# Splitting six experts' up weights during the last shared chunk, over stored residuals

### Which function is being tuned?

```python
def _swiglu(x, w1, w2, w3):
    return jax.nn.silu(x @ w1) * (x @ w2) @ w3
...
shared_out = jnp.sum(jax.vmap(lambda w1, w2, w3: _swiglu(x, w1, w2, w3))(shared_w1, shared_w2, shared_w3), axis=0)
scores = jax.nn.sigmoid(x @ router_w)
_, top_idx = jax.lax.top_k(scores + expert_bias, K)        # K = 2 of E = 16 experts
...
def body(acc, ws):
    w1, w2, w3, g = ws
    return (acc + _swiglu(xf, w1, w2, w3) * g[:, None], None)
routed_out, _ = jax.lax.scan(body, jnp.zeros_like(xf), (routed_w1, routed_w2, routed_w3, gf))
...
x = x + jnp.tanh(g_ffn[0]) * (shared_out + routed_out)
```

### Which lines change?

- `shared_w` now stands behind `x_sb`, and `w12_hi` begins at `x_sb`: the high parts of experts 0 to 7 lie on the residuals of chunks 0 to 7, those of 8 to 13 on the shared weights, those of 14 and 15 on the shared weights' high parts. `homes` and two of the `ys` buffers move from `x_sb` to `shared_hi`.
- Experts 0 to 5 are split in the steps 2 to 7 of the last shared chunk, after the stores of chunks 0 to 5 have landed. Expert 6 waits for the store of chunk 6, expert 7, the last of all, for that of chunk 7.
- The weights that share their place with the scattered rows, loaded late, are now those of the last two experts. The store of chunk 6 is issued behind them, no longer behind the end of the last chunk.
- The transfer of `homes` is issued ahead of the store of chunk 7 and no longer waits for it.
- Four small stores (`ticks`) raise each `ys_stored` by 16 first, so that tiles 1 to 5 can read their wait from the table too.

```diff
-        w12_hi = over("shared_w", 0, "w12_hi", [P, E, KC, 2 * RH], F32R)
+        w12_hi = over("x_sb", 0, "w12_hi", [P, E, KC, 2 * RH], F32R)
...
-        split_order = up_only + [e for e in range(E) if e not in up_only]
+        PRE = NCH - 2
+        up_words, down_words = KC * 2 * SH // expert_words, HT * D // expert_words
+        up_only = [e for e in range(NCH, E) if not up_words <= e - NCH < up_words + down_words]
+        split_order = list(range(NCH - 1)) + up_only + [e for e in range(NCH, E) if e not in up_only] + [NCH - 1]
...
@ SyncE
-                load_w12(slice(EARLY, E))
+                load_w12(slice(0, E - EARLY), w12_loaded)
...
-                load_w12(slice(0, EARLY))
-                sp.wait_ge(h_done, HT * NCH)
+                load_w12(slice(E - EARLY, E), w12_late_loaded)
                 store_base(NCH - 2)
...
                 sp.wait_ge(h_done, NCH * HT)
                 load_w3(slice(LATE, E))
-                store_base(NCH - 1)
-                sp.wait_ge(base_stored, 16 * NCH)
                 sp.dma_start(homes[:], slot_home.rearrange("(t p) o -> p t o", p=P), allow_slow_non_contiguous=True
                              ).then_inc(homes_loaded, 16)
+                store_base(NCH - 1)
...
@ GpSimd, store_tile(t, i)
-                    first = isinstance(t, int) and t < YS + 2
-                    if not first:
-                        prior = pool.value_load(tile_wait[0:1, bass.ds(t, 1)], min_val=16, max_val=16 * (TILES // YS))
+                    if not isinstance(t, int) or t >= 1:
+                        prior = pool.value_load(tile_wait[0:1, bass.ds(t, 1)], min_val=16, max_val=16 * (TILES // YS) + 16)
                     pool.wait_ge(home_ready, t + 1)
                     pool.wait_ge(ys_ready, t + 1)
-                    if first and t >= 1:
-                        pool.wait_ge(ys_stored[(t - 1) % YS], 16 * ((t - 1) // YS + 1))
-                    if not first:
-                        pool.wait_ge(ys_stored[(i - 2) % YS], (t - 2 - (i - 2) % YS) * (16 // YS) + 16)
+                    if not isinstance(t, int) or t >= 2:
+                        pool.wait_ge(ys_stored[(i - 2) % YS], (t - 2 - (i - 2) % YS) * (16 // YS) + 32)
                         pool.sem_inc(pool_holds, 1)
+                    if not isinstance(t, int) or t >= 1:
                         pool.wait_ge(ys_stored[(i - 1) % YS], prior)
...
+                for i in range(YS):
+                    pool.dma_start(ticks[i:i + 1, :], ident[0:1, 0:QUAD]).then_inc(ys_stored[i], 16)
+                for i in range(YS):
+                    pool.wait_ge(ys_stored[i], 16)
                 pool.wait_ge(tiles_ready, 2)
                 pool.wait_ge(homes_loaded, 16)
-                pool.wait_ge(base_stored, 16 * NCH)
+                pool.wait_ge(base_stored, 16 * PRE)
+                pool.wait_ge(last_stored, 32)
...
@ ScalarE, shared(c, i), step m
+                        if isinstance(c, int) and c == NCH - 1 and m >= HT - PRE:
+                            if m == HT - PRE:
+                                act.wait_ge(w12_loaded, 16 * 2 * KC)
+                                act.wait_ge(base_stored, 16 * PRE)
+                            high_w12(m - (HT - PRE))
...
-                act.wait_ge(w12_loaded, 16 * 4 * KC)
+                act.wait_ge(last_stored, 16)
+                high_w12(NCH - 2)
                 act.wait_ge(h_done, NCH * HT)
-                for n, e in enumerate(split_order):
-                    if n == len(up_only):
+                act.wait_ge(w12_late_loaded, 16 * 2 * KC)
+                for e in split_order[NCH - 1:]:
+                    if e == up_words + NCH:
                         act.wait_ge(act_used, NCH * HT)
-                    s.copy(w12_hi[:, e], w12[:, e]).then_inc(w12_hi_ready, 1)
+                    if e == NCH - 1:
+                        act.wait_ge(last_stored, 32)
+                    high_w12(e)
...
@ VectorE
+                        if isinstance(c, int) and c == NCH - 1 and m >= HT - PRE:
+                            low_w12(m - (HT - PRE))
...
-                for n, e in enumerate(split_order):
-                    if n == 2:
-                        add_outputs(NCH - 1)
-                    dve.wait_ge(w12_hi_ready, n + 1)
-                    v.tensor_tensor(w12_lo[:, e], w12[:, e], w12_hi[:, e].bitcast(F32), ALU.subtract
-                                    ).then_inc(w12_ready, 1)
+                low_w12(PRE)
+                add_outputs(NCH - 1)
+                for n in range(PRE + 1, E):
+                    low_w12(n)
```

More of the change, by code:

```diff
@@ L194, in flamingo_block @@
     dve_holds, pool_holds, sp_holds = sem("dve_holds"), sem("pool_holds"), sem("sp_holds")
-    x_sb = sbuf("x_sb", [P, NT, D])
-    x_chunks = x_sb[:].rearrange("p (c t) d -> p c t d", t=CHUNK_TILES)
     xn2_rows = nc.dram_tensor("xn2_rows", [P, NT, D], F32, kind="Internal").ap()
@@ L213, in flamingo_block @@
     tg = sbuf("tg", [P, 2])
+    x_sb = sbuf("x_sb", [P, NT, D])
+    x_chunks = x_sb[:].rearrange("p (c t) d -> p c t d", t=CHUNK_TILES)
     shared_w = sbuf("shared_w", [P, KC * 2 * SH + HT * D])
@@ L1097, in flamingo_block @@
         w12_lo = over("w12", 0, "w12_lo", [P, E, KC, 2 * RH], F32R)
-        w12_hi = over("shared_w", 0, "w12_hi", [P, E, KC, 2 * RH], F32R)
-        assert place["act_all"] + 4 * 8 * CH == place["shared_w"] + 4 * E * KC * 2 * RH
+        w12_hi = over("x_sb", 0, "w12_hi", [P, E, KC, 2 * RH], F32R)
         expert_words = KC * 2 * RH
-        up_only = [e for e in range(E) if e * expert_words < KC * 2 * SH
-                   or 0 <= e * expert_words - (KC * 2 * SH + HT * D) < KC * 2 * SH]
-        split_order = up_only + [e for e in range(E) if e not in up_only]
+        assert expert_words == CHUNK_TILES * D and place["shared_w"] == place["x_sb"] + 4 * NT * D
+        assert place["shared_hi"] == place["shared_w"] + 4 * (KC * 2 * SH + HT * D)
+        PRE = NCH - 2
+        up_words, down_words = KC * 2 * SH // expert_words, HT * D // expert_words
+        up_only = [e for e in range(NCH, E) if not up_words <= e - NCH < up_words + down_words]
+        split_order = list(range(NCH - 1)) + up_only + [e for e in range(NCH, E) if e not in up_only] + [NCH - 1]
+        assert E - NCH - up_words - down_words <= up_words
         LATE = E - 4 * KC * CH // (NR * D)
@@ L1131, in flamingo_block @@
         hid = [sb(f"hid{i}", [P, D]) for i in range(2)]
+        ticks = nc.dram_tensor("ticks", [YS, QUAD], F32, kind="Internal").ap()
         ys = [over("before", 0, "ys0", [P, D]), sb("ys1", [P, D])]
-        ys += [over("x_sb", (i + 1) * D, f"ys{2 + i}", [P, D]) for i in range(YS - 2)]
+        ys += [over("shared_hi", KC * SH + (i + 1) * D, f"ys{2 + i}", [P, D]) for i in range(YS - 2)]
         xsT_hi, xsT_lo = ([over("hot", (2 * part + i) * D, f"{name}{i}", [P, KC, P], F32R) for i in range(2)]
@@ L1151, in flamingo_block @@
         home_now = [sb(f"home_now{i}", [P, CHUNK_TILES, TOPK, 2], I32) for i in range(2)]
-        homes = over("x_sb", 0, "homes", [P, TILES, 2], I32)
+        homes = over("shared_hi", KC * SH, "homes", [P, TILES, 2], I32)
         tile_home = [sb(f"tile_home{i}", [P, 1], I32) for i in range(YS)]
         EARLY = 2 * CHUNK_TILES * D // (KC * 2 * RH)
-        rows = [w12[:, 0:EARLY].rearrange("p e c n -> p (e c n)").rearrange("p (i t d) -> p i t d", i=2, d=D)[:, i]
+        rows = [w12[:, E - EARLY:E].rearrange("p e c n -> p (e c n)").rearrange("p (i t d) -> p i t d", i=2, d=D)[:, i]
                 for i in range(2)]
@@ L1163, in flamingo_block @@
         bank = [ps(f"bank{i}") for i in range(8)]
-        w12_loaded, w12_hi_ready = sem("w12_loaded"), sem("w12_hi_ready")
+        w12_loaded, w12_late_loaded, w12_hi_ready = sem("w12_loaded"), sem("w12_late_loaded"), sem("w12_hi_ready")
         w12_ready = sem("w12_ready")
@@ L1188, in flamingo_block @@
         ys_stored = [sem(f"ys_stored{i}") for i in range(YS)]
-        base_stored = sem("base_stored")
+        base_stored, last_stored = sem("base_stored"), sem("last_stored")
         out_stored = sem("out_stored")
@@ L1219, in _, with load_w12 @@
                                  ).then_inc(rows_loaded[i], 16)
-                def load_w12(experts):
+                def load_w12(experts, done):
                     for kc in range(KC):
@@ L1225, in load_w12 @@
                                          w[experts, kc * P:(kc + 1) * P, :].rearrange("e p n -> p e n")
-                                         ).then_inc(w12_loaded, 16)
+                                         ).then_inc(done, 16)
                 def load_w3(experts):
@@ L1240, in store_base @@
                     sp.wait_ge(y_added, c + 1)
-                    sp.dma_start(sums_t[:, c], x_chunks[:, c]).then_inc(base_stored, 16)
+                    sp.dma_start(sums_t[:, c], x_chunks[:, c]).then_inc(base_stored if c < PRE else last_stored, 16)
                 for j in range(1, NCH // 2):
@@ L1269, in _ @@
```

(22 more changed lines are left out.)

### What does the profiler show before the change?

The page is one execution under the profiler, slowest core; times in us unless marked ns, Lnnn a source line. Parts: engine busy times, 40 slices in busy tenths (PEclk is TensorE's granted clock), DMA queues, the critical chain, the costliest instruction groups (busy, mean ns, idle before and its releaser), DMA issues.

```text
span 915.0 us, 14603 instructions
## 1 busy us (share of the span) xinstructions
PE 803.4 (88%) x4180; PEld 615.4 (67%) x4181; DVE 498.7 (55%) x1291; ACT 351.5 (38%) x676; POOL 321.0 (35%) x339
## 2 busy tenths in 40 slices
PE   3785999999998875699999999999569999999981
PEld 2552666666665543488888888888547888888870
DVE  2582767767766432385334334433765666666641
ACT  2223665665665662223233233332722222222220
POOL 3001012112111020127676275265004665654454
PEclk9795999999999987799999999999879999999996
DMA  8863637737637310665422312312544665665566
GB/s 145 235 192 108 197 104 208 220 105 207 197 105 256 106 47 32 232 209 164 115 66 84 103 50 77 103 69 77 165 32 77 103 103 92 101 100 89 94 139 154
DMA packets 106870, 115.74 MB, mean 126 GB/s; under 512 B 35037, under 2 KB 85581, under 8 KB 106701
## 3 DMA queue, kind: packets, MB, share of 16 engines
q1 hardware_dynamic: 73624, 85.15, 32.0%
q0 software_dynamic: 16640, 18.95, 12.5%
q10 hardware_dynamic: 16565, 11.12, 4.5%
HBM read 61.67 MB, written 57.41 MB: 130 GB/s over the span
## 4 chain that ended last, share of the span: by engine, by line
PE 42%; DVE 7%; DMA 5%; issue 2%; ACT 2%; POOLq 1%; DVEq 0%; POOL 0%; ACTq 0%
PE bank L1625 11%; PE bank L1626 11%; PE bank L1627 11%; PE bank L1698 6%; DMA sums<-ys,tile_home 5%; DVE w_lo L1554 2%; PE bank L1675 2%; PE bank L1691 1%; DVE x_sb L1544 1%; DVE act_s L1517 1%; ACT act_hi L1393 1%; ACT act_s L1391 1%; DVE act_lo L1520 1%; DMA xT<-xn2T_cols 0%; POOLq L1346 0%
## 5 line engine op out<-in xcount | busy, mean ns | idle before, releaser
L1356 POOL DMA_INDIRECT sums<-ys,tile_home x80 | 124.5, 1556 | 149.3 <-DVE ys L1582 97.4
L861 DVE TENSOR_REDUCE mx<-S 128x2 f32<-128x308 f32 x256 | 107.6, 472 | 44.5 <-PE S L1036 43.2
L1625 PE MATMUL bank<-xT_hi,s_hi 128*128 128x512 f32 x256 | 100.7, 393 | 1.6 <-DVE act_s L1517 1.2
L1517 DVE TENSOR_TENSOR act_s<-act_s,bank 128x512 f32<-128x512 f32 x64 | 44.1, 688 | 104.4 <-ACT act_s L1391 104.3
L1626 PE MATMUL bank<-xT_lo,s_hi 128*128 128x512 f32 x256 | 100.4, 392 | 0.0
L1627 PE MATMUL bank<-xT_hi,s_lo 128*128 128x512 f32 x256 | 99.6, 389 | 0.0
L693 ACT ACTIVATE probs<-S 128x512 f32<-128x512 f32 x160 | 89.9, 601 | 15.4 <-PE S L1048 8.2
L1330 POOL DMA_INDIRECT slots_x<-w,idx x64 | 67.7, 1058 | 70.8 <-DMA w<-xn_rows 49.3
L1625 PE MATMUL bank<-w_hi,xsT_hi 128*128 x160 | 70.9, 443 | 20.1 <-DVE xsT_lo L1561 20.1
L1391 ACT ACTIVATE act_s<-bank 128x512 f32<-128x512 f32 x64 | 38.2, 597 | 123.2 <-PE bank L1627 123.2
L1698 PE MATMUL bank<-w,hidT 128*128 x320 | 82.5, 380 | 0.4 <-issue 0.4
(11 more groups left out here) (176 smaller groups left out, 1573.2 us busy)
## 6 DMA issues: line engine op xcount, KB each, us to landing
q_st<-query_rows SPq DMA_DIRECT2D x48, 256.0 KB, 4.3
slots_x<-zeros SPq DMA_DIRECT2D x40, 256.0 KB, 4.4
xs<-slots_x ACTq DMA_DIRECT2D x78, 128.0 KB
w<-in_L_ffn_routed_w_dram SPq DMA_DIRECT2D x4, 1792.0 KB, 16.9
x_sb<-in_x_dram SPq DMA_DIRECT2D x8, 512.0 KB, 5.5
query_rows<-qh SPq DMA_DIRECT2D x16, 256.0 KB, 2.0
query_rows<-ql SPq DMA_DIRECT2D x16, 256.0 KB, 2.0
xn_rows<-xn2c SPq DMA_DIRECT2D x8, 512.0 KB, 5.4
```

The lines of the kernel that those rows point to most:

```text
L861: v.reduce_max(mx[:, t, :, p], bank(q, kind, u)[:, 0:2 * SK].rearrange("p (k i) -> p i k", i=2), AX).then_inc(sa_read, 1)
L1356: pool.indirect_dma_start(out=sums, out_offset=bass.IndirectOffsetOnAxis(ap=tile_home[i][:], axis=0), in_=ys[i][:], in_offset=None, comput ...
L1625: mm(out_, lhs_hi, rhs_hi, start=start, stop=False)
```

### What were the times without the change?

| | |
|---|---|
| median of three runs | 918.13 us (915.01 to 919.17) |
| the profiled execution, its span | 916.7 us, 915.0 us |
| TensorE matmul busy | 803.4 us, 88% |
| VectorE busy | 498.7 us, 55% |
| ScalarE busy | 351.5 us, 38% |
| GpSimd busy | 321.0 us, 35% |

### What was expected?

The prediction took TensorE, in the gap before the expert tiles, to be bound by VectorE's split of the up weights. Gap and first tiles' stores gave 918.1 - 2 - 2 = 914; it predicted 913.8 us, range 909.3 to 917.5.

### Faster or slower?

New time over old: 0.9925, so faster.

The kernel after takes 910.44 us (median of 9 runs, 908.20 to 915.61), against 917.40 us before (9 runs, 915.01 to 923.31): ratio 0.9925, 95% interval 0.9907 to 0.9943, or 7.0 us. Later runs of the kernel before beside the experiments bring its median to 917.26 us over 29 runs.

The account below looks back on a forecast made before the run.

Parts of the forecast that it names:

- VectorE's low parts bound the gap: Between shared network and expert tiles: with six low parts moved, the splits end at 665.6 instead of 671.2, 5.6 us at best.
- The transfer of the homes: On the queue ahead of the last chunk's store: about 6 us of work delays it, so the gap gives about 2 us.
- the landing of the store: Last chunk's store, behind the homes: lands near 667 instead of by 661.51, so the splits end near 669.5.
- The first tiles' serial stores: First six tile stores: each waits for the one ahead, costing TensorE about 2 us, which the wait from the table removes.
- The tail moves along unchanged: End of the kernel: the tail of stores and output copies moves along unchanged.
- The other side: Store lands only near 672, splits end 3 us later, small stores add nothing, no gain among the tiles: 921 us.
- the term of 2: Gap between shared network and expert tiles: gives about 2 us, as the store behind the homes delays expert 7's split.
- the 910.5 us given for homes that do not hold the store up: Alternative case: the gap gives its full 5.6 us and the tiles 2, 918.1 - 5.6 - 2 = 910.5.

### Why was the prediction right in the sign and in both causes, and wrong in the size of the first?

The measured outcome is 7.0 us, 917.4 to 910.4 us (ratio 0.9925, 0.9907 to 0.9943). Its main cause is the shorter gap between the shared network and the expert tiles, where TensorE waits for the up weights to be split into a high and a low part: with six experts' splits moved into the last shared chunk, the gap from the last shared cast to the first expert product fell from 22.48 to 17.26 us. With all of the change but the table of the first tiles' waits the kernel took 913.3 us instead of 917.3. That it is the gap and not another part of the change is shown by the kernel with three splits moved and not six: its gap is 2.9 us longer and its time 3.2 us. The first tiles' wait from the table is the second cause: alone it took the kernel to 915.6 us.

**VectorE's low parts bound the gap, and moving six of them shortens it by 5.6 us at best: right.** The sixth is made only behind the last cast, so five leave the gap, 5 x 1.135 = 5.7 us (the prediction's own terms give 651.4 + 14.1 = 665.5 and 5.7 too, where it wrote 665.6 and 5.6). The gap fell by 5.2 us, and by 5.70 us with the transfer of the homes behind the last store. With three inside the last chunk and not six it was 20.20 us, and the kernel took 913.6 us. The idle time in the shared chunk took the moved work: its steps stayed 4.18 us apart (650.87 - 646.68 = 4.19 us between ScalarE's last two activations after, 648.44 - 644.26 = 4.18 us before).

**The transfer of the homes (where each slot's row belongs), issued ahead of the last chunk's store, holds that store up so far that the gap gives only about 2 us: wrong, this is the step that failed.** The mechanism is there: the store took 8.3 us to land with the homes ahead of it and 3.1 us with the homes behind it. Its price was not the predicted 3.6 us (5.6 - 2) but 0.5: with the homes behind the store the first product came 0.5 us earlier after the last cast. That kernel took 909.45 us (ratio 0.9899, 0.9857 to 0.9941), an interval that holds a price of 0 as well as one of 3.6 us, so the 0.5 us rests on the two traces.

The term that was mis-sized is the landing of the store. The prediction put it near 667 us in the times of the trace before, 17.2 us behind the last cast (649.8); it landed 13.9 us behind it (666.1 - 652.2). The homes' own share was nearly right: about 6 us were expected, and with the homes behind the store it landed 5.2 us earlier, 8.65 us after the cast. Wrong was the moment on which they were put, the landing before (661.5, 11.7 us after the cast): without the homes the store would now land 3.1 us sooner than that. The same change had taken 0.75 MB out of the queue ahead of it: the store of the last chunk but one and the first two tile loads are now issued some 10 us earlier, counted to the last cast. And the expert weights were asked for 1.36 us ahead of that cast, where before it was 0.34 us behind it. How the 3.1 us divide between the two no run shows. SyncE's timeline, before:

```profile
648.44 0.34 SPq L1241 DMA_DIRECT2D sums<-x_sb  x1
648.82 1.27 SPq L1263 DMA_DIRECT2D xs<-slots_x  x2
650.13 1.10 SPq L1230 DMA_DIRECT2D w<-in_L_ffn_routed_w_dram  x2
```

and after:

```profile
640.47 0.47 SPq L1244 DMA_DIRECT2D sums<-x_sb  x1
640.97 1.41 SPq L1265 DMA_DIRECT2D xs<-slots_x  x2
650.86 1.00 SPq L1233 DMA_DIRECT2D w<-in_L_ffn_routed_w_dram  x2
651.91 1.38 SPq L1272 DMA_DIRECT2D homes<-slot_home  x1
657.78 5.34 SPq L1244 DMA_DIRECT2D sums<-x_sb  x1
```

The DMA view after, 630 to 720 us, has the homes' time to landing:

```profile
homes<-slot_home SPq DMA_DIRECT2D x1, 80.0 KB, 13.3
```

The one expert that waits for this store, expert 7, is split last, behind eight low parts that kept VectorE busy until 14.6 us after the cast. With the store's landing at 13.9 us and 1.05 us for the high part the two paths end nearly together, and VectorE stood idle for 0.38 us. The prediction had also let the later of the two count: with 13.9 in place of 17.2 us its own sum gives a gap some 5.3 us shorter. The page "DMA: Bandwidth & Descriptors" of the Trainium skill, section "Queues, rings and completion order", says that each DMA engine takes the descriptors of one issuer's queue in order. The trace agrees: the store landed at 666.1, behind the homes that had been issued first (651.91 + 13.3 = 665.2 us).

**The first tiles' serial stores (each of the first six waited for the one ahead) cost TensorE about 2 us, and the table gives them back: right.** Before, TensorE waited 0.43 and 1.52 us at 705 and 710 us; after, not at all there. With the table alone the kernel took 915.6 us (ratio 0.9973, 0.9953 to 0.9993), 1.7 us less than before. With the shorter gap and serial stores TensorE's two waits were 1.70 us each, and the table was worth 913.27 - 910.44 = 2.8 us on top of the splits; whether it is really worth more there, the intervals don't decide, and why the waits are longer there stays open.

**The tail moves along unchanged: not quite.** The chain that ends last goes from store to store in every trace, from 853 us on before and from 817 us on after (from 827 to 837 us on in the four kernels with parts of the change or another order). The stretch from the 61st tile to the end took 73.6 us after, against 70.3 before, and 70.8 to 72.1 us in those four. So some 0.5 to 3.3 us of the lead may be given back there; one profile for each kernel can't price it. It did not eat the gain: the kernel with the gap 2.9 us longer took 3.2 us more.

**The other side, a store landing near 672 us and small stores that add up to 921 us: did not come.** The splits waited 0.38 us for the store, and the four small stores were issued in 2.04 us from 637.0 us on, 42 us before the first tile's store.

The time, 910.44 us, lies inside the range of 909.3 to 917.5, 3.4 us below the predicted 913.8. The gap gave 3.2 us more than the term of 2, and the kernel before took 917.4 and not 918.1 us: 918.1 - 2 - 2 - 3.2 - 0.7 = 910.2. That the time is also the 910.5 us given for homes that do not hold the store up is luck: they did hold it up, by 5.2 us, and nearly all of that fell into time in which VectorE was busy. The gain of 0.75% is of the kind "faster by over 0.5%", to which the prediction gave 0.46 and thus no more than to a change within 0.5% (0.47).

### What carries over to other kernels?

When a change reorders transfers on one queue, work out anew when the queue is empty: what left it counts as much as what was put in. A wait that comes on top of an engine's own work costs only what sticks out behind that work, so price both from the same event and take the longer. And serial waits kept as a special case for the first tiles of a pipeline can stall it many tiles later, when the buffers run out: here the pauses came at the ninth and tenth tile, not at the second.

### What did the runs show of the hardware?

TensorE's granted clock was at its lower level (0.50 to 0.52, 1.2 GHz of 2.4) when the expert products began, after 10 to 16 us of idleness, and how long it stayed there did not follow from the length of the gap. The windows of the kernel after, and of the one with the splits moved and serial stores (length, busy time and count of each engine, then the granted clock, the DMA share and GB/s):

```profile
669.48:674.00 4.52, 4.52 (x12) 3.54 (x13) 0.78 (x2) 0.76 (x2) 0.00 (x0) 0.51 0.05 10
674.00:680.00 6.00, 6.00 (x34) 4.99 (x32) 3.06 (x10) 1.89 (x5) 0.79 (x1) 1.00 0.22 61
```
```profile
664.22:670.10 5.88, 5.88 (x15) 4.51 (x16) 0.85 (x2) 0.76 (x2) 0.00 (x0) 0.50 0.08 25
670.10:676.00 5.90, 5.90 (x34) 4.96 (x33) 3.44 (x10) 1.90 (x5) 1.24 (x1) 0.98 0.16 44
```

The gap was the same, 17.3 and 17.2 us, the slow stretch 4.52 and 5.88 us. Over the six traces it ran from 3.3 to 5.9 us, worth up to 1.3 us between two executions: part of what makes one trace's span a poor measure of a change of this size.

The homes, 80 KB in pieces of 8 bytes, kept the DMA engines busy for some 5 us in the trace of the kernel before (from 662.5 to 667.5 us; 90% or more from 663.0 to 667.25). While they were in the queue the issue of the next store alone took 5.34 us of SyncE's time, against 0.34 us with the homes behind it, and 1.88 us where the store was issued 9.3 us after the homes and not 5.9. The page "DMA: Bandwidth & Descriptors" of the Trainium skill, section "Specifications", asks for 512 bytes or more in a transfer for full rate; with 14 to 22 GB/s during the homes the trace agrees.
